# A window-attention block on eight cores: matmuls that spread a factor row read 32 rows in place of 128

## The diff under test

A spread reads only the 32 partitions of chunk k, of both operands. The rows left out are zero in `pick_row[:, k, :]`. The number of matmuls, their columns, the banks that they write, their order and their waits stay as they were.

```diff
@@ norm_spread
                 n = first_norm(t) if kind == "scale1" else second_norm(t)
                 pe.wait_ge(S["rstd_rows_in"], n)
                 bank_free((kind, t, k))
-                mm(ps[:, NORM_BANK[kind, t, k], :], pick_row[:, k, :], rstd_rows[:, 0 if kind == "scale1" else 1, :],
-                   start=True, stop=True).then_inc(S["ln_mm"], 1)
+                rows = slice(32 * k, 32 * k + 32)
+                mm(ps[:, NORM_BANK[kind, t, k], :], pick_row[rows, k, :],
+                   rstd_rows[rows, 0 if kind == "scale1" else 1, :], start=True, stop=True).then_inc(S["ln_mm"], 1)
```

## The program it belongs to

```python
# layer 0, per image, channels last (64 channels), windows of 8 x 8 pixels, 4 heads
xn = layernorm(x) * g1 + b1
q, k, v = xn @ qkv_w + qkv_b            # per window: 64 tokens
x = x + softmax(q @ k.T * scale + bias) @ v @ proj_w + proj_b
xn = layernorm(x) * g2 + b2
x = x + gelu(xn @ w1 + c1) @ w2 + c2 + depthwise_conv3x3(x)
# layer 1: taps of a 3x3 filter from the mean over the image, then
out = low(x, taps) * lamb_l + x * (lamb_h + 1)
```

## Where the time went without the edit

| | before |
|---|---|
| median of 3 runs | 1218.15 us (1216.74 to 1219.01) |
| the profiled execution | 1217.04 us, span 1215.3 us on its slowest core |
| TensorE matmul busy | 1090.0 us (90%), 16907 instructions recorded |
| TensorE weight load busy | 536.6 us (44%) |
| VectorE busy | 988.4 us (81%) |
| ScalarE busy | 790.2 us (65%) |
| GpSimd busy | 302.8 us (25%) |
| chain that ended last | PE 72%, DVE 13%, ACT 6%, SP queue 3%, issue 2%, DMA 2% |
| granted TensorE clock of the cores | 0.959 to 0.970 of full speed |

### Profiler output for the unedited kernel

One profiled execution on the slowest core, in us unless ns is written; L12 is line 12 of the kernel. 1 busy time (PEld: TensorE's weight loads), 2 busy tenths in 40 slices (PEclk: granted clock), 3 DMA queues, 4 the chain that ended last, 5 costly groups with the idle time before them and its releaser, 6 DMA issues.

```text
span 1215.3 us, 38424 instructions; the slowest of 8 cores (1210.3 to 1215.3 us)
## 1 busy us (share of the span) xinstructions
PE 1090.0 (90%) x16907; PEld 536.6 (44%) x16954; DVE 988.4 (81%) x1444; ACT 790.2 (65%) x1218; POOL 302.8 (25%) x211
## 2 busy tenths in 40 slices
PE   4889999999999999999999999999999999557884
PEld 1453545445453535353536353545454455123331
DVE  5447898988889888888888888888989888875853
ACT  1537576676767675758676767676766767336665
POOL 6011313131313131304041312213131310101444
PEclk9889999999999999999999999999999999678897
DMA  3001010102010102010100101011101000279996
GB/s 97 3 3 39 3 37 27 44 3 72 3 72 4 71 3 72 2 73 2 59 16 37 38 37 36 38 36 38 37 25 49 3 37 12 95 181 206 279 313 171
DMA packets 41743, 72.06 MB, mean 59 GB/s; under 512 B 8728, under 2 KB 35232, under 8 KB 37610
## 3 DMA queue, kind: packets, MB, share of 16 engines
q1 hardware_dynamic: 35074, 44.59, 13.5%
q10 hardware_dynamic: 3176, 16.81, 3.4%
q0 software_dynamic: 3328, 8.20, 2.2%
HBM read 34.84 MB, written 33.62 MB: 56 GB/s over the span
## 4 chain that ended last, share of the span: by engine, by line
PE 72%; DVE 13%; ACT 6%; SPq 3%; issue 2%; DMA 2%; POOL 1%; another core or an unknown queue 1%; ACTq 0%; POOLq 0%; DVEq 0%
PE ps L649 10%; PE ps L733 9%; PE ps L720 9%; PE ps L628 6%; PE ps L664 6%; PE ps L615 5%; PE ps L552 5%; DVE mx L1165 5%; PE ps L565 4%; PE ps L581 3%; PE ps L508 3%; PE ps L516 3%; ACT rows_out L867 3%; SPq L287 2%; PE ps L587 2%
## 5 line engine op out<-in xcount | busy, mean ns | idle before, releaser
L418 POOL TENSOR_TENSOR rstd<-var,half_neg 128x32 f32<-128x32 f32 x32 | 186.7, 5834 | 789.4 <-DVE var L1144 789.4
L948 ACT ACTIVATE rows_in<-ps 128x512 f32<-128x512 f32 x256 | 132.2, 602 | 113.5 <-PE ps L628 113.3
L993 ACT ACTIVATE rows_in<-ps,hidden 128x512 f32<-128x512 f32 x256 | 156.0, 688 | 62.8 <-PE ps L720 62.8
L1165 DVE TENSOR_REDUCE mx<-ps 128x8 bf16<-128x512 f32 x256 | 162.6, 682 | 30.5 <-PE ps L587 30.5
L1183 DVE SCALAR_TENSOR_TENSOR rows_in<-rows_in,channels 128x1024 f32<-128x1024 f32 x128 | 164.0, 1281 | 6.4
L1183 DVE SCALAR_TENSOR_TENSOR f<-x,channels,f 128x1024 f32<-128x1024 f32 x128 | 163.0, 1281 | 5.6 <-issue 0.3
L876 ACT ACTIVATE rows_in<-ps,vecs,qmask 128x512 f32<-128x512 f32 x128 | 99.6, 778 | 95.1 <-PE ps L552 94.2
L720 PE MATMUL ps<-z,w 64*128 64x512 f32 x512 | 134.5, 635 | 9.8 <-DVE z L1254 8.8
L649 PEld LDWEIGHTS ps<-rows_in,v 128*64 128x64 f32 x4096 | 124.7, 138 | 22.8 <-issue 22.1
L649 PE MATMUL ps<-rows_in,v 128*64 128x64 f32 x4096 | 133.5, 223 | 0.4 <-DVE z L1303 0.4
L733 PE MATMUL ps<-rows_in,hidden 128*64 128x512 f32 x512 | 123.8, 605 | 0.0
(11 more groups left out here) (194 smaller groups left out, 1529.2 us busy)
## 6 DMA issues: line engine op xcount, KB each, us to landing
rows_out<-in_x SPq DMA_DIRECT2D x16, 1024.0 KB, 5.8
rows_in<-y_scratch SPq DMA_DIRECT2D x10, 1024.0 KB, 12.5
y_scratch<-f ACTq DMA_DIRECT2D x8, 1024.0 KB, 4.6
y_scratch<-rows_in ACTq DMA_DIRECT2D x7, 1024.0 KB, 4.5
out<-rows_out SPq DMA_DIRECT2D x28, 192.0 KB
out<-rows_out POOLq DMA_DIRECT2D x28, 192.0 KB, 6.0
rows_in<-y_scratch SPq DMA_DIRECT2D x3, 896.0 KB, 14.5
rows_in<-y_scratch SPq DMA_DIRECT2D x3, 768.0 KB, 17.1
```

Source lines behind the costliest of these rows:

```text
L418: return tt(rstd[:], var[:], half_neg[:], ALU.pow).then_inc(S[signal], 1)
L948: actf(prob[:, o % 2, b, :], ps[:, s_bank + b, :], ACT.Exp).then_inc(S["exp_done"], 1)
L993: actf(hid[:, k % 2, j, :], ps[:, f_banks[j], :], ACT.Gelu, bias=b_1[:, j // 2:j // 2 + 1]).then_inc(S["gelu_done"], 1)
L1165: V.tensor_reduce(mx[:].rearrange("p (a c) -> p a c", c=32)[:, 2 * (j % 2):2 * (j % 2) + 2, c0:c0 + 4], ps[:, guard_bank(k, j // 2) + j % ...
```

## Expected

TensorE, busy 90% of the span, was taken to bound the kernel where the change acts; 46 pairs x 0.21 us = 9.7 us, less a little for VectorE, made about 9 us saved: 1209 us, range 1202 to 1216.

## Measured

The edit hardly moved the run time (+0.27%).

The changed kernel takes 1220.65 us (median of 8 runs, 1219.93 to 1222.29) where the kernel before takes 1218.09 us beside it: a ratio of 1.0027, 95% interval 1.0018 to 1.0036. It is slower by some 3 us, and 9 us faster was forecast.

The account below looks back on a forecast made before the run.

Parts of the forecast that it names:

- Two neighbouring 32-row spreads overlap: Paired spreads of chunks 0 and 1, and 2 and 3: each pair should shrink from 0.54 us to 0.33, by 0.21.
- Two pairs a tile of the first norm lie in TensorE's own stretch: First norm, 15 tiles: two pairs of spreads in each stand in TensorE's own stretch and save 0.21 us a pair.
- The pair of chunks 2 and 3 of the second norm saves as well: Second norm, 16 tiles: this pair stands in TensorE's own stretch and saves 0.21 us in each.
- The sum of 9.7 us: First-norm pairs and second-norm pairs of chunks 2 and 3 together: 46 x 0.21 = 9.7 us saved.
- stretches that VectorE ends: 13% of the chain: a little is taken off the 9.7 us for these, leaving about 9 us.
- The other second-norm pair gives nothing, since TensorE waits for VectorE there: Second norm, chunks 0 and 1: TensorE waits for VectorE, which needs the pair's first half only, so nothing is gained.
- The way to a slower kernel that was named: 0.16 us of issue moves behind the spreads, pairs not fully overlapping: 7.4 us lost, 1225 us; slower at all given 0.06.

## Afterwards

### Why the prediction was wrong

**The main cause.** The kernel is slower because the change makes the first pair of the second norm's spreads in every tile narrow (32 rows and not 128), the only matmuls in a gap of 1.8 us in which TensorE waits for VectorE. TensorE's granted clock then falls from 1.00 (2.4 GHz) to 0.50 (1.2 GHz) behind that gap, 10 times a core where it fell 1.5 times before, and the matmuls behind it run slower. With that one pair put back on 128 rows, and all the others left on 32, the kernel took 1209.71 us where the kernel before took 1216.94, with 1.4 falls a core. With that pair alone on 32 rows it took 1232.68 us, with 13.8 falls.

**Two neighbouring 32-row spreads overlap: right.** A pair takes 0.32 us in the chain and took 0.54. The Trainium skill, on the page TensorEngine Tiling (Array Packing), section Key Properties, says that different tiles of the array can run matmuls in parallel. By that rule, the trace agrees.

**Two pairs a tile of the first norm lie in TensorE's own stretch: right.** With the gap's pair wide, a tile took 63.00 us in place of 63.44, two savings of 0.22.

**The pair of chunks 2 and 3 of the second norm saves as well: wrong, by 16 x 0.21 = 3.4 us.** The matmuls behind it start 1.38 us after VectorE's last two maxima begin, before and after the change; the pair's 0.22 us turned into a wait for them, 0.17 us of issue becoming 0.39. The sum of 9.7 us should have been 6.3, and only 0.7 was taken off for stretches that VectorE ends; the kernel with the gap's pair wide gained 7.2 (5 to 9 by its interval).

**The other second-norm pair gives nothing, since TensorE waits for VectorE there: the step that failed.** It was taken for free because its time is off the path, and the gap does have the same length after the change: it is 1.77 us long with the narrow pair and 1.77 or 1.78 with the wide one. But it was also what TensorE did in its gap. Between the changed kernel and the one with this pair wide lie (1220.65 - 1218.09) + (1216.94 - 1209.71) = 9.8 us and 8.7 falls a core, 1.1 us for each. In the chain one fall cost 1.13 us over the matmuls behind the gap (4.06 us where 2.93 is normal). So 7.2 us gained and 9.8 lost make the 2.6 us by which the kernel is slower. The prediction had no term for the clock. The Trainium skill, on the page TensorE: Matmul & The Clock Gate, section What's actually happening, says that a clock gate is set by how busy the engine has been recently. By that rule, the runs agree: with two additional 128-row matmuls in the gap the kernel took 1209.27 us, without one fall in the tiles. How long TensorE is busy is not the whole of it: with three 32-row matmuls in the gap it was busy 0.72 us there, with two 128-row ones 0.60, and the former kernel had 9.3 falls a core and the latter 1.4.

**The way to a slower kernel that was named: wrong.** It was said that 0.16 us of issue ahead of a 128-row spread might move behind it. There is no such issue time: it is the place of a spread whose record is missing on the slowest core, and where all are recorded (core 0 of the kernel before) the pair takes 0.54 us with none ahead of it. The saving of a pair was worked out from 0.54 us, so it is not touched by this. After the change the 128-row matmuls behind a pair follow with none either. The outcome was slower, by another way that was not named.

### What to carry to other kernels

Before an instruction that stands in a gap of TensorE is made cheaper, look at what it does for the clock: work that costs no time where it stands can be what keeps the matmuls behind it at 2.4 GHz. When time per tile goes up without a new wait in the chain, compare the granted clock in short windows around each gap, and try the change with the gap's own instructions left as they were; here that turned 0.3% slower into 0.6% faster. And a saving that stands just ahead of a matmul which waits for another engine is to be taken off the sum, however surely it shows in the chain. Last, before idle time is read as a cost, count the records: where the spreads had 128 weight loads and 81 matmuls, the missing matmuls ran unrecorded, and other cores of the same run had all 128.

### What the runs showed of the hardware that was not expected

- The rows that a matmul uses bear on the clock, not only how long the engine is in use. Three 32-row matmuls in the gap, busy 0.72 us together, left 9.3 falls a core (1221.80 us); two 128-row matmuls, busy 0.60 us, left 1.4 (1209.71 us). Their weight loads were narrow and wide with them, and the two were not parted.
- Additional work made the kernel faster: 32 matmuls whose results are overwritten took the time from 1220.65 us (1218.09 for the kernel before beside it) to 1209.27 us (1216.94 beside it).
- Two neighbouring 32-row matmuls of 512 columns take 0.32 us, as long in the chain as the four of the maximum spreads take together (0.33 us). Two 128-row ones take 0.54 us, also right behind the 32-row score matmuls, with no issue time ahead of them.
